# A fused layer norm and hub-graph network: first tile centred only, its scale folded into the raw weights

**Trace summary.** The page is one execution under the profiler, slowest core; times in us unless marked ns, Lnnn a source line. Parts: engine busy times, 40 slices in busy tenths (PEclk is TensorE's granted clock), DMA queues, the critical chain, the costliest instruction groups (busy, mean ns, idle before and its releaser), DMA issues.

```text
span 68.8 us, 1207 instructions; the slowest of 8 cores (67.4 to 68.8 us)
## 1 busy us (share of the span) xinstructions
PE 61.8 (90%) x306; PEld 31.7 (46%) x306; DVE 54.3 (79%) x155; ACT 46.0 (67%) x91; POOL 35.4 (51%) x107
## 2 busy tenths in 40 slices
PE   1999899989999999899999999999999999999300
PEld 1999684434354233364444444443444444446100
DVE  4776279899997989368988997799999999956500
ACT  0701700793999869999399699999999999500000
POOL 5000000736799899999998049189836836000000
PEclk9999999999999999999999999999999999999999
DMA  0789799999300000000000000000520941999650
GB/s 0 274 168 155 189 322 324 329 341 350 138 7 10 0 0 0 0 0 0 0 10 0 0 0 0 0 0 0 238 76 36 403 172 41 393 391 304 241 163 26
DMA packets 3170, 8.77 MB, mean 128 GB/s; under 512 B 340, under 2 KB 856, under 8 KB 3160
## 3 DMA queue, kind: packets, MB, share of 16 engines
q1 hardware_dynamic: 3008, 8.52, 37.9%
q10 hardware_dynamic: 152, 0.13, 0.6%
HBM read 4.46 MB, written 4.19 MB: 126 GB/s over the span
## 4 chain that ended last, share of the span: by engine, by line
PE 53%; DVE 15%; DMA 12%; ACT 8%; SPq 2%; issue 2%; POOL 2%; DVEq 0%; POOLq 0%
PE ps_ring L1240 30%; PE ps_ring L1210 18%; DMA x_sb<-x 12%; DVE stats L809 9%; ACT h_f L584 6%; PE ps_cs L1240 2%; ACT g_f L602 1%; DVE meanvar L814 1%; SPq L349 1%; PE ps_mv L1264 1%; DVE nmr L846 1%; DVE nrm L831 1%; PE ps_cs L1174 1%; DVE nrm L822 1%; ACT std L575 1%
## 5 line engine op out<-in xcount | busy, mean ns | idle before, releaser
L1240 PE MATMUL ps_ring<-g_split,w_t 128*128 128x512 f16 (+1 forms) x78 | 15.9, 363 | 0.0
L965 DVE SCALAR_TENSOR_TENSOR h_f<-ps_ring,sc,x_sb 128x512 f32<-128x512 f32 (+1 forms) x16 | 10.7, 708 | 1.5 <-PE ps_ring L1240 1.2
L584 ACT ACTIVATE h_f<-x_sb,nmr,rstd 128x1024 f32<-128x1024 f32 x8 | 9.9, 1238 | 2.4 <-DVE nmr L846 1.8
L1240 PEld LDWEIGHTS ps_ring<-g_split,w_t 128*128 128x128 f16 x78 | 7.5, 98 | 8.3 <-issue 0.6
L809 DVE BATCH_NORM_STATS2 stats<-x_sb 128x6 f32<-128x512 f32 x16 | 10.7, 678 | 0.7 <-DMA x_sb<-x 0.7
L1210 PE MATMUL ps_ring<-h_split,w_t 128*128 128x512 f16 x48 | 10.5, 379 | 0.0
L457 POOL TENSOR_TENSOR h_split<-h_f,h_split 128x1024 f16<-128x1024 f32 x4 | 8.4, 2126 | 0.2
L954 DVE SCALAR_TENSOR_TENSOR g_split<-g_f,q,g_split 128x1024 f16<-128x1024 f32 x6 | 7.5, 1280 | 0.5 <-POOL g_split L497 0.5
L617 ACT ACTIVATE g_f<-g_f,bq,sc 128x1024 f32<-128x1024 f32 x6 | 7.4, 1232 | 0.7 <-DVE bq L898 0.7
L1210 PE MATMUL ps_ring<-h_f,w_t 128*128 128x512 f32 x16 | 7.7, 612 | 0.0
L1210 PE MATMUL ps_ring<-h_f,w_raw 128*128 128x512 f32 x16 | 7.3, 597 | 0.2 <-ACT h_f L584 0.2
(11 more groups left out here) (123 smaller groups left out, 92.7 us busy)
## 6 DMA issues: line engine op xcount, KB each, us to landing
x_sb<-x SPq DMA_DIRECT2D x7, 512.0 KB, 11.4
out<-h_f SPq DMA_DIRECT2D x6, 512.0 KB, 3.3
out<-h_f SPq DMA_DIRECT2D x3, 256.0 KB, 3.0
x_sb<-x SPq DMA_DIRECT2D x2, 256.0 KB, 3.1
adj_sb<-adj SPq DMA_DIRECT2D x1, 256.0 KB, 6.4
out<-h_f SPq DMA_DIRECT2D x1, 128.0 KB, 3.3
out<-h_f ACTq DMA_DIRECT2D x1, 128.0 KB, 3.6
bias_rows<-b ACTq DMA_DIRECT2D x2, 1.0 KB
```

Source lines behind the costliest of these rows:

```text
L584: nc.scalar.activation(h_f32[:, n, k], x_sb[:, n, k], ACT.Relu, bias=nmr[:, n, k:k + 1], scale=rstd[:, n, k:k + 1], accum_out=h_sum[:, k, ...
L965: V.scalar_tensor_tensor(result[:, n, m, cols], place(n, m, cols), sc2[:, m:m + 1], x_sb[:, n, m, cols], ALU.mult, ALU.add).then_inc(s_o[n ...
L1240: ins = MM(place(n, m, cols), w[:, m * P:(m + 1) * P], src[:, cols], start=z == 0, stop=z == len(terms) - 1)
```

**Starting point.**

| | us |
|---|---|
| time, median of 3 runs (70.86 to 70.98) | 70.87 |
| the profiled execution's own time | 70.64 |
| its span, slowest core (all: 67.4 to 68.8) | 68.8 |
| TensorE matmul busy | 61.8 (90%) |
| VectorE busy | 54.3 (79%) |
| ScalarE busy | 46.0 (67%) |
| GpSimd busy | 35.4 (51%) |
| granted clock of the cores | 0.985 to 0.999 |

**Computes.**

```python
def _construct_adj(x, k):
    fv = x.mean(axis=1)
    nf = fv / jnp.linalg.norm(fv, axis=1, keepdims=True)
    sim = nf[:, :, None] * nf[:, None, :]
    _, idx = jax.lax.top_k(sim, kk + 1)
    idx = idx[..., 1:]
    ...
    adj = jnp.zeros((Bn, Nn, Nn), x.dtype).at[b_ix, r_ix, idx].set(1.0)
    adj = jnp.maximum(adj, jnp.swapaxes(adj, 1, 2))
    return adj.at[:, d, d].set(1.0)

def _gc(x, adj, W, b):
    deg = adj.sum(axis=2, keepdims=True)
    h = x @ W.T + b
    return jnp.einsum('bij,bjh->bih', adj / deg, h)

h = jnp.maximum(_layernorm(x, axis=-1), 0.0)
# _L0_gnn_ref(h, adj, b1, adj, b2):
#   graph built from h; xr = swapaxes(h, 1, 2)
#   relu(_gc(xr, graph, adj, b1)), then _gc(., graph, adj, b2), swapped back
x = x + _L0_gnn_ref(h, adj, L0_gnn_b1, adj, L0_gnn_b2)
```

**Patch.**

- For tile (0,0), ScalarE makes `relu(x - mean)`; it waits for the negated mean alone. The tile's scale per row goes into half k = 0 of `w_raw` as VectorE copies it from PSUM, and into a vector `scalehot`, that replaces `onehot` in the column sums of this tile. GpSimd multiplies the row sum of the centred tile by the scale. The Newton steps remain, the shift is dropped.
- The transposes of the raw weights go to two PSUM banks and signal per half k; VectorE copies k = 0 (with the scale), ScalarE copies k = 1. The products wait for their own half.
- VectorE reads the flag into a register before the output of the last tile instead of after it.
- GpSimd clears one more 128 x 64 constant, and a few semaphores that nothing waited for are not made.

```diff
--- before.py
+++ after.py
@@ -82,6 +82,9 @@
         w_t = sb("w_t", [P, 2, KT, S], F16)
         ident = sb("ident", [P, P])
         onehot = sb("onehot", [P, 2 * 32])
+        scalehot = sb("scalehot", [P, 2 * 32])
+        minus_mean = sb("minus_mean", [P, 1])
+        centred_sum = sb("centred_sum", [P, 1])
         ramp = sb("ramp", [P, QUAD])
         ramp_t = sb("ramp_t", [P, QUAD])
         ones = sb("ones", [1, P])
@@ -164,7 +167,8 @@
         w_transposed = sem("w_transposed")
         w_ready = sem("w_ready")
         w_raw_transposed = sem("w_raw_transposed")
-        w_raw_ready = sem("w_raw_ready")
+        w_raw_ready = [sem(f"w_raw_ready{k}") for k in range(KT)]
+        s_centre = sem("minus_mean_ready")
         x_in = [[[sem(f"x_in{n}_{k}_{hf}") for hf in range(NH if (n, k) == TILES[0] else 1)] for k in range(KT)]
                 for n in range(B)]
         s_fvset = sem("ranking_buffers_set")
@@ -198,8 +202,8 @@
         s_gemm1 = sem("gemm1_done")
         s_aside = sem_per_tile("product1_set_aside")
         s_g = sem_per_tile("g_ready")
-        s_ghi = sem_per_tile("g_hi_ready")
-        s_glo = sem_per_tile("g_lo_ready")
+        s_ghi = sem_per_tile("g_hi_ready", 1)
+        s_glo = sem_per_tile("g_lo_ready", 1)
         s_gq = [sem(f"g_with_q_ready{k}") for k in range(KT)]
         s_u = [sem(f"hub_value_ready{n}") for n in range(B)]
         s_uchain = sem("dve_hub_value_chain")
@@ -318,6 +322,14 @@
         HUBS_OF_ACT = 4
         PRODUCT1_RAW = (0,)
 
+        CENTRED = TILES[0]
+        RAW_UNITS = (2, UNIT_OF["gemm1", 0, 1])
+
+        def raw_bank(k):
+            return ps_ring[RAW_UNITS[k]][:, 1]
+
+        first_scale = scalehot[:, QUAD:QUAD + 1]
+
         def product1_scale(n, m):
             return sc1_raw[:, 0:1] if n in PRODUCT1_RAW else sc1[:, m, 0:1]
 
@@ -384,11 +396,12 @@
         def _(pool):
             pool.memset(ident[:, :], 0.0).then_inc(s_cleared, 1)
             pool.memset(onehot[:, :], 0.0).then_inc(s_cleared, 1)
+            pool.memset(scalehot[:, :], 0.0).then_inc(s_cleared, 1)
             pool.memset(eps_t[:, :], EPS * HS ** -2).then_inc(consts, 1)
             pool.memset(ones[:, :], 1.0).then_inc(consts, 1)
             pool.memset(rows_used[:, :], 0.0).then_inc(s_cleared, 1)
             pool.memset(flags[:, :], 0.0).then_inc(s_cleared, 1)
-            pool.wait_ge(s_cleared, 4)
+            pool.wait_ge(s_cleared, 5)
             pool.memset(onehot[:, 32:33], 1.0).then_inc(consts, 1)
             pool.memset(best1[:, :], FILLER).then_inc(s_fvset, 1)
             pool.memset(fv[:, N:N + 8], FILLER).then_inc(s_fvset, 1)
@@ -401,6 +414,13 @@
                 steps[0] += 1
                 ins.then_inc(s_pchain, 1)
                 pool.wait_ge(s_pchain, steps[0])
+
+            def centred_total():
+
+                n, k = CENTRED
+                pool.wait_ge(s_norm, 1)
+                pool.wait_ge(s_h[n][k], 1)
+                link(pool.tensor_scalar(h_sum[:, k, n:n + 1], centred_sum[:, :], first_scale, None, ALU.mult))
 
             def norm(n, k):
 
@@ -504,6 +524,7 @@
                 pool.tensor_scalar(x_sb[:, n, m], x_sb[:, n, m], 1.0, b2_t[:, m:m + 1], ALU.mult, ALU.add
                                    ).then_inc(s_xb[n][m], 1)
 
+            centred_total()
             bound()
             add_bias2(0, 0)
             for tile in NORM_ON_POOL:
@@ -575,6 +596,18 @@
                 nc.scalar.activation(std[:, n, k:k + 1], meanvar[:, n, k, 1:2], ACT.Sqrt, bias=eps_t[:, 0:1],
                                      scale=HS ** -2).then_inc(s_std, 1)
 
+            def h_centred(n, k):
+
+                act.wait_ge(s_centre, 1)
+                nc.scalar.activation(h_f32[:, n, k], x_sb[:, n, k], ACT.Relu, bias=minus_mean[:, 0:1], scale=1.0,
+                                     accum_out=centred_sum[:, 0:1]).then_inc(s_h[n][k], 1)
+
+            def weights_raw_back(k):
+
+                act.wait_ge(w_raw_transposed, k + 1)
+                nc.scalar.activation(w_raw[:, k], raw_bank(k)[:, k * S:(k + 1) * S], ACT.Copy
+                                     ).then_inc(w_raw_ready[k], 1)
+
             def h_tile(n, k):
 
                 if (n, k) in NORM_ON_POOL:
@@ -644,7 +677,8 @@
                                      bias=q8[:, n, m:m + 1]).then_inc(s_ghi[n][m], 1)
 
             std_dev(0, 0)
-            h_tile(0, 0)
+            h_centred(0, 0)
+            weights_raw_back(1)
             std_dev(0, 1)
             weights_scaled()
             h_tile(0, 1)
@@ -745,7 +779,7 @@
                 for w in (1, 2, 4, 8, 16):
                     ci.link(V.tensor_scalar(ramp[:, w:2 * w], ramp[:, 0:w], float(w), None, ALU.add))
                 ci.link(V.transpose(ramp_t[:, :], ramp[:, :]))
-                dve.wait_ge(s_cleared, 4)
+                dve.wait_ge(s_cleared, 5)
                 for q in range(NQ):
                     rows = slice(QUAD * q, QUAD * (q + 1))
                     ins = V.tensor_tensor(ident[rows, rows], ramp[rows, :], ramp_t[rows, :], ALU.is_equal)
@@ -763,10 +797,12 @@
                                 ps_bias[:, 0:KT].rearrange("p (m o) -> p m o", o=1), AX.X, ALU.max,
                                 apply_absolute_value=True).then_inc(s_b1abs, 1)
 
-            def weights_raw_back():
-
-                dve.wait_ge(w_raw_transposed, 1)
-                V.tensor_copy(w_raw[:, :, :].rearrange("p k s -> p (k s)"), ps_ring[2][:, 1]).then_inc(w_raw_ready, 1)
+            def weights_raw_back(k):
+
+                dve.wait_ge(w_raw_transposed, k + 1)
+                dve.wait_ge(s_norm, 1)
+                V.tensor_scalar(w_raw[:, k], raw_bank(k)[:, k * S:(k + 1) * S], first_scale, None, ALU.mult
+                                ).then_inc(w_raw_ready[k], 1)
 
             def row_max():
 
@@ -835,6 +871,17 @@
                 cn.reach()
                 cn.mark(V.tensor_scalar(nrm[:, n, 2, k:k + 1], nrm[:, n, 1, k:k + 1], nrm[:, n, 0, k:k + 1],
                                         -0.5 * HS ** -2, ALU.mult, ALU.mult))
+
+            def centre(n, k):
+
+                dve.wait_ge(s_var, TURN[n, k] + 1)
+                V.tensor_scalar(minus_mean[:, 0:1], meanvar[:, n, k, 0:1], -1.0, None, ALU.mult).then_inc(s_centre, 1)
+
+            def newton_c_centred(n, k):
+                cn.reach()
+                dve.wait_ge(s_cleared, 5)
+                ins = V.tensor_scalar(first_scale, nrm[:, n, 2, k:k + 1], 1.5, nrm[:, n, 0, k:k + 1], ALU.add, ALU.mult)
+                ins.then_inc(s_norm, 1)
 
             def newton_c(n, k):
                 cn.reach()
@@ -970,8 +1017,12 @@
             for hf in range(NH):
                 bn_part(0, 0, hf)
             bn_end(0, 0)
-            norm(0, 0)
-            weights_raw_back()
+            centre(0, 0)
+            inverse_std(0, 0)
+            newton_a(0, 0)
+            newton_b(0, 0)
+            newton_c_centred(0, 0)
+            weights_raw_back(0)
             row_max()
             bn_part(0, 1, 0)
             row_floor()
@@ -1037,6 +1088,7 @@
             flag_out()
             output(2, 1)
             output(3, 0)
+            flag = read_flag(dve, "any_dve")
             output(3, 1)
             dve.wait_ge(s_chain, c.n)
 
@@ -1137,7 +1189,7 @@
                     read(V.tensor_tensor(dst, dst, half(any_x[:, m], hf), ALU.add))
                 dve.wait_ge(s_chain, c.n)
 
-            when_flagged(dve, any_dve)
+            when_flagged(dve, any_dve, flag)
 
         @block.tensor
         def _(pe):
@@ -1150,14 +1202,15 @@
                 for k in range(KT):
                     for m in range(KT):
                         at = (k * KT + m) * P
-                        ins = nc.tensor.transpose(ps_ring[2][:, 1, at:at + P], adj_sb[:, m, k * P:(k + 1) * P],
+                        ins = nc.tensor.transpose(raw_bank(k)[:, at:at + P], adj_sb[:, m, k * P:(k + 1) * P],
                                                   ident[:, :])
-                ins.then_inc(w_raw_transposed, 1)
+                    ins.then_inc(w_raw_transposed, 1)
 
             def weights():
 
                 pe.wait_ge(s_wscaled, KT)
-                pe.wait_ge(w_raw_ready, 1)
+                for ready in w_raw_ready:
+                    pe.wait_ge(ready, 1)
                 for k in range(KT):
                     for m in range(KT):
                         at = (k * KT + m) * P
@@ -1171,7 +1224,8 @@
                     pe.wait_ge(s_h[n][k], 1)
                     for q in range(NQ):
 
-                        ins = MM(ps_cs[QUAD * q:QUAD * (q + 1), 0:QW], onehot[:, QUAD - n:2 * QUAD - n],
+                        hot = scalehot if (n, k) == CENTRED else onehot
+                        ins = MM(ps_cs[QUAD * q:QUAD * (q + 1), 0:QW], hot[:, QUAD - n:2 * QUAD - n],
                                  h_f32[:, n, k, q * QW:(q + 1) * QW],
                                  start=(n == 0 and k == 0), stop=(n == B - 1 and k == KT - 1))
                 if end == KT:
@@ -1195,7 +1249,9 @@
```

(4 more changed lines are left out.)

**Predicted.** On the slowest core it took TensorE's gapless work through the fillers, VectorE's wait for x tile (0,1) and the final store as bounds; gains 0 + 0 + 0 gave 70.85 us, range 70.50 to 71.15.

**Outcome.** The changed kernel took 70.13 us (median of 21 runs, 69.69 to 70.56) against 70.69 us for the kernel before beside it (21 runs, 70.34 to 70.98).

A forecast was written before the change was run, and what follows sets the result against it.

The forecast's parts named there:

- The end, the step that failed: Last tile's output: the moved flag read fits VectorE's 0.61 us idle; ScalarE's final store still closes the span, gain 0.
- VectorE's shorter work: At the start: VectorE's earlier release runs into the load wait until 10.32, gain 0; other cores 0.1 to 0.2 us at most.
- the zero of the sum: Gain 0 for VectorE's earlier release at the start, one term of the sum 0 + 0 + 0.
- The first product: TensorE's start: h of tile (0,0) comes some 1.3 us sooner, but the product still follows the fillers at about 10.06, gain 0.
- The fear of the other side: Before the last output: the register load outlasts gap and small slack, delaying output and store 0.3 us, to 71.2; slower 0.19.

**Why the prediction was wrong.**

The cause of the outcome: the kernel became 0.8% faster by two small gains that add, VectorE's flag read moved ahead of the last output (about 0.5%) and the raw weights copied in halves on two engines (0.2 to 0.4%). Centring, the part that names the change, shows no gain of its own beside them. Some 0.2 us of the distance between the predicted 70.85 us and the measured 70.13 is no effect of the change: the kernel before itself measured 70.69 us beside it, where 70.87 had been its time before.

1. **The end, the step that failed: 0.5%.** With VectorE's flag read alone moved ahead of the last output the kernel took 70.47 us against 70.87 (ratio 0.9949, 0.9917 to 0.9982). The prediction said that the last store closes the span and that moving the read saves nothing. That holds on the slowest core that it read, where VectorE was at the common exit 0.1 us before SyncE, the engine that waits for the stores. It never asked when VectorE reaches the exit on the others. In the kernel before, VectorE's read (0.55 to 0.87 us) follows its last output, then comes the branch, and 3.2 to 4.3 us after the branch VectorE is at the exit. In the four kernels with the read behind the last output VectorE arrived there after SyncE on 17 of 32 cores, by up to 0.8 us; in the four with the read moved, on none of 32. The mean time from the last store's issue to the end fell from 4.31 to 3.96 us. VectorE's late exit accounts for 0.13 us of that: the time from the store's landing to the end fell from 0.51 to 0.39 us. The other 0.21 us are stores that landed sooner, and why they did is open. The late exit is not the whole gain for another reason too: of the four executions with the read last, only one has a slowest core on which VectorE came clearly after SyncE, by 0.2 us. That the place of the read is worth 0.5% is shown; that VectorE's late exit makes all of it is not. The Trainium skill ("Runtime: NRT & Kernel Launch", section "Instruction fetch mechanics") states that a taken branch to a target outside the fetched window has to fetch that page by DMA before it can go on. The traces agree: on all 64 cores of the eight kernels that keep VectorE's path, one 8 KB packet on instruction queue q14 starts 1.0 to 2.2 us behind VectorE's branch and takes 0.3 to 1.9 us, and VectorE is at the exit 1.1 to 1.6 us after it; on the 16 cores of the two kernels with that path left out there is no such packet.

2. **The start: 0.2 to 0.4%.** The change with the flag read put back behind the last output took 70.38 us against 70.87 (ratio 0.9962, 0.9927 to 0.9997). The prediction gave VectorE's shorter work no value in its sum, since the slowest core waits for x tile (0,1) until 10.32 us anyway, and 0.1 to 0.2 us at most on others. It read one core and took it for the kernel. On cores 4, 5 and 7 of the same execution, with spans of 68.5, 68.6 and 68.4 us against its 68.8, VectorE goes from the copy of the weights to the row maximum to the statistics of tile (0,1) without a wait for a load, and on cores 4 and 7 this way ends in TensorE's wait of 0.23 us for `h` of tile (3,1) at 27 us. Which core is last, and which load is late, changes from execution to execution (core 0 was the slowest here, core 6 after the change), so what frees most cores lowers the slowest. Copying in halves on two engines cut that way from 1.84 to 1.38 us on a core without a late load, and TensorE's way from the first transpose to the last store from 56.3 to 56.0 us. In the time, four pairs of kernels that differ by the halves alone gave quotients of 1.0004, 0.9963, 0.9961 and 0.9979, 0.2% or 0.2 us on average. So the zero of the sum was wrong; that the term is above the 0.2 us that the prediction allowed for it is not shown. With halves and the moved flag read and no centring the kernel took 70.07 us against 70.67 (0.9912, 0.9880 to 0.9943), the whole gain.

3. **The first product: right.** The prediction said that `h` of tile (0,0), though 1.3 us earlier (some 1.4 us were measured on the slowest core), brings nothing, as the filler products stand before the first product. In all kernels the first product starts 1.9 to 2.0 us after the first transpose on nearly every core where nothing is late, and an order with fewer fillers was not tried. Centring alone measured 1.0001 (0.9969 to 1.0033). Centring added to the halves, with VectorE's flag read and general path left out of both, made 0.9918 of 0.9922. What it does take away is TensorE's wait where the first x tile lands late (0.18, 0.40 and 0.84 us on three cores of the kernel before), and that didn't show in these times. One comparison speaks for a gain: with the flag read at the end, halves and centring took 70.38 us and halves alone 70.77.

4. **The fear of the other side: unfounded.** The prediction's way to a slower kernel was a register load that outlasts VectorE's gap and delays the last store. The moved register load takes 0.97 us on core 4 of the changed kernel, longer than VectorE's wait of 0.61 us before the last tile. But it starts at 61.2, while VectorE still works on the output before, and the last output starts in time at 62.51. The Trainium skill ("DMA: Bandwidth & Descriptors", section "Latency and other measured facts") gives such a load a floor of about 0.6 us; VectorE's 0.55 to 0.97 us in the kernels before and after agree roughly, ScalarE's own read, at 0.29 to 0.35 us, lies below it, and the measurement decides.

Left open are the exact sizes of the two gains, since every ratio has an interval of 0.3% to each side; for the change with the read put back the medians alone would give 0.7% and not 0.4%. Halves alone, with the flag read at the end, measured 1.0004 (0.9973 to 1.0036), though the trace shows their 0.3 us at the start and halves with centring, the flag read at the end as well, did gain (0.9962). In that execution three cores waited for a late first tile and five left on VectorE's late exit, with a mean of 4.48 us from the last store's issue to the end. Chance, within the intervals, isn't excluded either. Nor is it shown whether the moved read has to do with the last store landing in 3.6 instead of 3.8 us (means of four executions each): with VectorE's flag read and general path left out it took 3.6 us in one execution and 3.9 us in the other, while the time gained stayed the same (0.9922 and 0.9918).

**What to carry to other kernels.**

Before a span is called closed by its last store, look when each engine arrives at the common exit: a register read and a branch behind an engine's last work can arrive later than a store that lands 3 us after its issue, and the read can be issued earlier, beside that engine's work. On several cores read every core within 1% of the slowest; a wait for a load on the slowest core of one execution doesn't make the work beside it free. An operand that is ready earlier gives nothing while fillers in a fixed order stand before its use.

**What the hardware showed that was not expected.**

- From VectorE's branch over its general path to its arrival at the exit took 3.1 to 4.3 us, with one 8 KB instruction packet on DMA queue q14 in between on every one of 64 cores; ScalarE's took 0.2 us (branch 65.0, exit 65.2, on core 4 of the changed kernel). With VectorE's path left out there was no such packet, and VectorE was at the exit at 63.4 (core 0 of the whole change without it), right behind its last work.
- The same one-word register read took 0.29 to 0.35 us on ScalarE, 0.46 to 0.70 us on SyncE and 0.54 to 0.99 us on VectorE, over all runs.
